# Matrix products issued in quarters of 32 weight columns in place of halves of 64

**Trace summary.** The page is one execution under the profiler, slowest core; times in us unless marked ns, Lnnn a source line. Parts: engine busy times, 40 slices in busy tenths (PEclk is TensorE's granted clock), DMA queues, the critical chain, the costliest instruction groups (busy, mean ns, idle before and its releaser), DMA issues.

```text
span 408.1 us, 12220 instructions
## 1 busy us (share of the span) xinstructions
PE 320.1 (78%) x5228; PEld 252.3 (62%) x5228; DVE 238.2 (58%) x584; ACT 153.3 (38%) x273; POOL 65.7 (16%) x50
## 2 busy tenths in 40 slices
PE   0844689888759689897889899887876897985845
PEld 0332457776538469676668787776764884874634
DVE  0522468884985967877827758395552644523441
ACT  1011165543441444553446456444604233321210
POOL 1299930000402203113000000000000000000000
PEclk9958699996987969999969999999996898996978
DMA  4298324243380640832803916556259001020010
GB/s 125 69 268 181 128 73 131 61 144 81 64 94 2 107 51 4 120 41 40 117 4 76 113 37 94 76 100 77 41 93 105 4 17 66 2 75 6 27 51 26
DMA packets 39165, 30.50 MB, mean 75 GB/s; under 512 B 4424, under 2 KB 38184, under 8 KB 39112
## 3 DMA queue, kind: packets, MB, share of 16 engines
q1 hardware_dynamic: 38744, 29.57, 38.4%
q10 hardware_dynamic: 368, 0.16, 0.2%
HBM read 10.58 MB, written 2.13 MB: 31 GB/s over the span
## 4 chain that ended last, share of the span: by engine, by line
PE 40%; issue 28%; DVE 12%; DMA 9%; SPq 5%; ACT 3%; POOL 3%; POOLq 0%; ACTq 0%; DVEq 0%
PE m_ps L944 25%; PE s_ps L944 4%; DMA k_st<-low 4%; SPq L517 3%; PE o_ps L944 3%; PE t_ps L944 3%; DMA q_st<-max_t 3%; POOL rstd L587 2%; DVE neg_max L855 2%; PE o_ps L942 2%; DVE t_ps L874 1%; DVE rest L839 1%; ACT prob L693 1%; DMA w_out_rep<-in_w_out 1%; DMA q_st<-low 1%
## 5 line engine op out<-in xcount | busy, mean ns | idle before, releaser
L693 ACT ACTIVATE prob<-t_ps,lift 128x512 f32<-128x512 f32 x128 | 85.8, 686 | 87.5 <-PE t_ps L944 31.9
L855 DVE TENSOR_REDUCE neg_max<-s_ps 128x2 f32<-128x512 f32 x96 | 64.1, 687 | 25.8 <-PE s_ps L944 25.3
L587 POOL TENSOR_TENSOR rstd<-var_eps,minus_half 128x2 f32<-128x2 f32 (+1 forms) x16 | 30.0, 1882 | 279.7 <-DVE var_eps L788 279.7
L944 PE MATMUL o_ps<-v_sb,prob 128*64 128x64 f32 x1536 | 63.3, 227 | 0.2 <-ACT prob L693 0.2
L944 PEld LDWEIGHTS o_ps<-v_sb,prob 128*64 128x64 f32 x1536 | 60.1, 142 | 2.0 <-issue 0.5
L944 PE MATMUL t_ps<-q_st,k_st 98*64 98x256 bf16 x384 | 41.5, 294 | 11.8 <-DMA q_st<-max_t 6.9
L944 PE MATMUL s_ps<-k_st,q_st 96*64 96x256 bf16 x384 | 41.6, 291 | 8.7 <-DVE neg_max L855 6.5
L944 PE MATMUL m_ps<-xn,w_sb 128*64 128x256 f32 x384 | 47.2, 389 | 0.4 <-DVE rest L839 0.4
L944 PEld LDWEIGHTS m_ps<-xn,w_sb 128*64 128x64 f32 x384 | 29.1, 142 | 10.5 <-issue 1.5
L851 DVE TENSOR_REDUCE neg_max<-s_ps 128x4 f32<-128x512 f32 x32 | 21.8, 688 | 19.7 <-PE s_ps L942 19.7
L944 PEld LDWEIGHTS s_ps<-k_st,q_st 96*64 96x64 bf16 x384 | 23.0, 117 | 16.7 <-DVE neg_max L855 8.9
(11 more groups left out here) (113 smaller groups left out, 469.5 us busy)
## 6 DMA issues: line engine op xcount, KB each, us to landing
bias_kq<-bias_dram SPq DMA_DIRECT2D x6, 512.0 KB, 8.0
q_st<-high SPq DMA_DIRECT2D x24, 128.0 KB, 3.7
k_st<-high SPq DMA_DIRECT2D x24, 128.0 KB, 4.6
w_sb<-in_w SPq DMA_DIRECT2D x3, 768.0 KB, 4.6
q_st<-mid SPq DMA_DIRECT2D x16, 128.0 KB, 4.2
k_st<-mid SPq DMA_DIRECT2D x16, 128.0 KB, 6.2
v_sb<-v_sb SPq DMA_DIRECT2D x16, 68.0 KB, 4.3
x_in<-in_x SPq DMA_DIRECT2D x4, 256.0 KB, 4.2
```

Of the source, the lines that this page charges most:

```text
L587: pool.tensor_tensor(rstds[u % NB][:, 0:n], vars_eps[u % NB][:, 0:n], minus_half[:, 0:n], ALU.pow)\
L693: nc.scalar.activation(prob[(n - 1) % NPROB][:], t_ps[(n - 1) % 2][:, :], ACT.Exp, scale=SCALE, bias=lift[:]).then_inc(exp_done, 1)
L855: v.tensor_reduce(out=neg_max[u % 2][:, :, j], in_=s_ps[(n - 1) % 2][:, :].rearrange("p (q k) -> p q k", q=2), axis=AX.X, op=ALU.max, nega ...
L944: ins = nc.tensor.matmul(dst[half], weights[:, half], moving, **flags)
```

**Timings so far.**

| | before |
|---|---|
| time, median of 3 runs | 412.37 us (409.09 to 413.37) |
| profiled execution: its own time | 409.94 us |
| profiled execution: span | 408.1 us |
| mean granted TensorE clock, share of full speed | 0.902 |
| TensorE matmul busy | 320.1 us, 5228 instructions |
| TensorE weight load busy | 252.3 us, 5228 instructions |
| VectorE busy | 238.2 us |
| ScalarE busy | 153.3 us |
| GpSimd busy | 65.7 us |

**Task.**

```python
x = x + _L0_conv_ref(_gn(x), ...)   # 8 heads over 256 channels as positions, relative bias, 16 features a head
x = x + _L1_conv_ref(_gn(x), ...)   # 16 heads over the 256 tokens of an image, rotary positions
x = x + _L2_conv_ref(_gn(x), ...)   # 16 heads, in chunks of 64 tokens, each sees its own and the last chunk
x = x + _L3_conv_ref(_gn(x), ...)   # attention along rows and along columns of the image, distance bias
# the core of each:
q, k, v = projections of x                     # x @ W, 256 -> 256 each
attn = softmax(q @ k.T * scale + bias)
out  = (attn @ v) @ w_out (+ bias)
```

**Change tried.** The helper issues every product with at least 32 weight columns in parts of 32 columns, each into its own quarter of the output partitions. A product of 128 columns becomes four matmuls, one of 64 columns (layer 2) becomes two. The moving operand stays whole in each part, save in the values products, where 32 columns are streamed in place of 64; the tile `v_sb` gets 32 columns of margin at its end in place of 64.

```diff
 CHUNK = 64
+COLUMNS = 32
...
 VPART = D + 1
-WIDE = 64
+WIDE = 32
...
             def mm(dst, weights, moving, **flags):
 
-                if weights.shape[-1] < P:
+                if weights.shape[-1] < COLUMNS:
                     return nc.tensor.matmul(dst, weights, moving, **flags)
-                for half in (slice(0, CHUNK), slice(CHUNK, P)):
-                    ins = nc.tensor.matmul(dst[half], weights[:, half], moving, **flags)
+                for first in range(0, weights.shape[-1], COLUMNS):
+                    part = slice(first, first + COLUMNS)
+                    ins = nc.tensor.matmul(dst[part], weights[:, part], moving, **flags)
                 return ins
```

**Estimate beforehand.** The prediction took TensorE to bound the kernel for most of its length. From 412 us it took 50 for faster float32 products and added 23 for added matmuls, clock and other engines: about 385 us, range 360 to 424.

**After the run.** Run time went up by 7.7%.

The changed kernel takes 442.62 us (median of 4 runs, 439.99 to 444.84) against 411.64 us beside it: a ratio of 1.077, 95% interval 1.071 to 1.083. It is slower, and lies above the predicted range. Times given are medians of all runs of a kernel; the ratios leave out runs more than 1.5% above the fastest of the same kernel.

The account below looks back on a forecast made before the run.

Parts of the forecast that it names:

- bfloat16 scores as unchanged: Scores on TensorE: two bfloat16 halves already fill the array, so four quarters should take the same 0.22 us.
- a float32 matmul streams at its own rate on its own strip of columns: Float32 products into m_ps: four strips double the rate, a projection falls from 1.8 towards 0.9 us, saving 50 us.
- the whole forecast of "faster": Whole kernel: faster by over 1%, given a chance of 0.54.
- the added matmuls at 16 ns each: Over 10,000 matmuls in place of 5228, priced at the shortest distance seen, in layer 2 scores of 64 columns.
- The values steps, forecast to cost 5 us more: Values products: 32 matmuls of a step need 0.51 us against 0.47, about 5 us in 128 steps.
- the layer 2 scores, forecast to double: Shifted scores of layer 2: they double, 0.26 us more in each of 32 items, some 8 us.
- the strongest way to the other side: Float32 keeps its column rate, added matmuls cost 13 us or more, about 424 us; slower by over 1% had 0.30.
- the lower clock and the other engines: VectorE's maxima and stack transfers take up released time, and a more often pausing TensorE is clocked lower: 10 us or so.

**Why the prediction was wrong.**

**The main cause of the slowdown is that TensorE runs out of instructions.** Its program arrives during the run in blocks of 16 KB, about 256 instructions, and never did two of them start less than 3.29 us apart. Four quarters in place of two halves double the instructions (41 blocks to 81), while nearly all steps take as long as before or less, so a block is used up before the next is there. The gaps between matmuls at one place of each block of 256 instructions sum to 58.6 us in the changed kernel against 17.8 before, while the other places stay at 15 us each on average. Two experiments bear this out. With the values products streaming 64 columns again, so that the steps are as long as before and the clock is 0.894 against 0.902, the changed kernel took 442.8 us, still 30 us more than the kernel before, with 49.1 us of gaps at that place. With 4720 weight loads added to the changed kernel, and no matmul, it took 491.1 us in place of 442.6, and 39.2 us of the added 48.5 stand at that same place; 2360 loads added to the kernel before brought it to 428.0 us with no added gaps there (14.2 us).

Point by point:

- The prediction took bfloat16 scores as unchanged, since two halves of 64 columns already fill the array. Right: 0.22 us for eight quarters, 0.22 for four halves.
- It took it that a float32 matmul streams at its own rate on its own strip of columns, so that four strips would halve a projection from 1.8 to 0.9 us, worth 50 us. This step failed: a projection takes 1.81 us (32 quarters) after and 1.79 (16 halves) before. The starts come twice as close, 112 ns before and 57 after, but each matmul covers half as many weight columns: 128 of them take 0.22 us either way. The rows of halves alone couldn't tell that, and the whole forecast of "faster" hung on it.
- It priced the added matmuls at 16 ns each, the shortest distance that the trace before showed. Undisturbed, quarters start 8 to 9 ns apart. The values steps, forecast to cost 5 us more, got 0.19 us shorter each, 24 us in 128 steps, and the layer 2 scores, forecast to double from 0.25 us, take 0.27 to 0.31. So the 16 ns were no floor of issue.
- It named as the strongest way to the other side that float32 keeps its rate and the added matmuls cost 13 us or more, 424 us in the end. The condition came true, the price didn't: what a matmul costs here isn't its place in the array but its two instructions' share of a block, and the supply of instructions stood at nothing in the sum. At 3.29 us for 256 instructions a pair costs at least 26 ns where the supply binds, three times its 9 ns. In the kernel before a pair comes every 29 ns in the values steps, 55 in the scores and 112 in the projections, and only the short scores of layer 2, at 16 ns, come faster, so nearly nothing was lost to it.
- It gave the lower clock and the other engines together 10 us. The clock did fall, from 0.902 to 0.857. The part of the change that streams 32 columns in place of 64 in the values products does that alone: put into the kernel before by itself, in halves, it took 425.6 us against 412.4 at a clock of 0.859, with no more instructions. In quarters this part is free: with 64 columns put back the changed kernel took 442.8 us at a clock of 0.894. There it shortens the values step from 0.45 to 0.28 us, and both effects about cancel.

The 31 us are thus a balance: 41 us more of gaps at block borders and a longer time at the lower clock (126 us against 80), less 24 us of shorter values steps, some of which only became waiting for the next block. With 64 columns put back the time at the lower clock is 93 us, so most of what was added goes with the narrow streams; whether directly or by the longer pauses that they bring stays open. So does what sets the 3.3 us, since no run changed the transfer itself.

**What to carry to other kernels.**

Count instructions as a resource of an engine: divide the length of a dense stretch by its blocks of 256 instructions, and where it comes near the 3.3 us that blocks kept here at the least (4.3 in the median of the changed kernel), a finer split can lose even if each piece runs for free. Look for pauses with no releaser in the middle of a product, and count the instructions between them; an equal count is the sign of supply. A split should then be tried over all products of a stretch, as a mix of column widths pays about 0.1 us at each change, and a rate read from pairs of halves says nothing on what quarters will do.

**What the runs showed of the hardware that was not expected.**

- The transfer of a block itself takes 1.16 us (median of 81), but the next starts 3.29 us after its start at the earliest, 4.3 in the median, and the matmul that waited follows the landing by 1.5 us (median of the pauses of over 0.3 us at the border). The blocks take 1.4% of the DMA engines' time, so it isn't the sum of their transfers that fills the round; what does isn't shown.
- A float32 product of 256 streamed columns takes 0.22 us for each 128 weight columns, in two halves or in four quarters alike.
- In halves, 16 float32 matmuls took 0.47 us with 64 streamed columns and 0.44 with 32; in quarters, 32 took 0.45 and 0.28. The Trainium skill, page "TensorEngine Tiling (Array Packing)", section Instruction Overhead, puts some 60 cycles on each matmul, so that few streamed columns cost as much as 60. The halves agree with it, with 27 ns at 32 columns and 29 at 64; the quarters don't, with 9 ns at 32 columns and 14 at 64, and there the measurement decides.
